# Five one-hot units, gathers spread over the rounds, and a fill of zeros between two gathers

## The diff under test

Two more fields make a fifth one-hot unit, so fifteen units (120 gathers) are left. Its one-hot rows, remainder and last part lie in `w1`, `w2` and reused slots. Of the gathers 18 start at once; the others are spread between the products so that each unit is there eight products ahead of its transposition (about one per 1.14 products up to product 80, then one per two products up to 143). A quad unit is transposed one or two rounds ahead of its first use. A round is `added` if no gather is left at its start, or if its number is odd: that gives rounds 25, 27, 29, 31, 33, 35 and 36 to 47. After each gather but the first nine, GpSimd waits for its last fill and fills 256 columns of `last_z` with zeros.

```diff
--- before.py
+++ after.py
@@ -37,7 +37,10 @@
 
 GATHER_LEAD = 8
 
-GATHERED_FIRST = 24
+
+GATHERED_FIRST = 18
+
+BREATH = 256
 
 
 def pair_index(i, j):
@@ -45,7 +48,7 @@
 
 
 
-HOT_FIELDS = [2, 3, 4, 12, 17, 24, 27, 28]
+HOT_FIELDS = [2, 3, 4, 12, 17, 24, 27, 28, 29, 32]
 HOT_UNITS = len(HOT_FIELDS) // 2
 
 LANES = 128
@@ -99,16 +102,24 @@
 
         self.added = []
         for r in range(self.quad_start[0] + 2, len(self.rounds)):
-            if self.is_quad(r) and self.gather_after[-1] <= ROUND * (r + 1):
+            gathers = any(after >= ROUND * r for after in self.gather_after)
+            if self.is_quad(r) and (not gathers or r % 2):
                 self.added.append(r)
 
     def gather_times(self):
 
 
         parts = 2 * CHUNKS
-        after = [0] * GATHERED_FIRST + list(range(1, parts * (UNITS - HOT_UNITS) - GATHERED_FIRST + 1))
-        for u in range(HOT_UNITS + GATHERED_FIRST // parts, UNITS):
-            assert after[parts * (u + 1 - HOT_UNITS) - 1] + GATHER_LEAD <= self.transposed_at(u)
+        after = [0] * GATHERED_FIRST
+        at, g = 0, GATHERED_FIRST
+        while g < parts * (UNITS - HOT_UNITS):
+
+            steps = [((max(0, self.transposed_at(u) - GATHER_LEAD) - at) / (parts * (u + 1 - HOT_UNITS) - g), u)
+                     for u in range(HOT_UNITS + g // parts, UNITS)]
+            step, u = min(steps)
+            for n in range(parts * (u + 1 - HOT_UNITS) - g):
+                after.append(1 + int(at + step * n))
+            at, g = max(0, self.transposed_at(u) - GATHER_LEAD), parts * (u + 1 - HOT_UNITS)
         return after
 
     def mixed(self, u):
@@ -128,9 +139,7 @@
         if u < HOT_UNITS:
             return 0
         if u >= PAIRED:
-
-            gathered = 2 * CHUNKS * (u + 1 - HOT_UNITS) - GATHERED_FIRST + GATHER_LEAD
-            return max(ROUND * -(-gathered // ROUND), self.transposed_at(u - 1) // ROUND * ROUND + ROUND)
+            return ROUND * (self.first_round(u) - 2 + u % 2)
         return next(d for d, duo in enumerate(self.duos) if u in duo[1:])
 
     def tile_pairs(self, d, half):
@@ -203,11 +212,16 @@
 
         hot = [prod[:, n // 2, n % 2, :].bitcast(BF16) for n in range(PROD_SLOTS)]
         hot += [x[:, u, :].bitcast(BF16) for u in range(HOT_UNITS, UNITS)]
+        hot += [w1[:, b, :].bitcast(BF16) for b in range(NBLK - 1)]
         hot_tables = [prod[:, PROD_SLOTS - 1 - u, :, :] for u in range(HOT_UNITS)]
         hot_ids_sb = [prod[:, PROD_SLOTS - 1 - HOT_UNITS - u // 2, u % 2, :].bitcast(I16) for u in range(HOT_UNITS)]
         hot_rest = [x_quad[:, 2 * u:2 * u + 2, :] for u in range(QUADS)] + [zT[:, 0:2, :]]
-        hot_last = [zT[:, 2 + u, :].bitcast(BF16) for u in range(HOT_UNITS)]
-        assert HOT_UNITS * per_lane <= len(hot) and HOT_UNITS <= len(hot_rest) and 2 + HOT_UNITS < NBLK
+        hot_rest.append(w2[:, :, :].rearrange("p (s k) n -> p s (k n)", s=2))
+        hot_last = [zT[:, 2 + u, :].bitcast(BF16) for u in range(NBLK - 3)] + [w1[:, NBLK - 1, :].bitcast(BF16)]
+
+        assert HOT_UNITS * per_lane <= len(hot) + per_lane
+        assert HOT_UNITS <= len(hot_rest) and HOT_UNITS <= len(hot_last)
+        assert PROD_SLOTS // 2 <= PROD_SLOTS - HOT_UNITS - -(-HOT_UNITS // 2)
 
         h1 = [prod[:, m // 2, m % 2, :] for m in range(M1)]
         h2 = [prod[:, M1 // 2 + m // 2, m % 2, :] for m in range(M2)]
@@ -217,7 +231,7 @@
         z_ps = psum("z_ps", [ROWS, BANK])
         t_ps = psum("t_ps", [ROWS, BANK])
 
-        hot_ps = [y_ps[:, 2, 0, :], y_ps[:, 2, 1, :], y_ps[:, 1, 0, :], t_ps[:, :]][4 - HOT_UNITS:]
+        hot_ps = [y_ps[:, 2, 0, :], y_ps[:, 2, 1, :], y_ps[:, 1, 0, :], y_ps[:, 1, 1, :], t_ps[:, :]]
         h1_ps = [t_ps[:, :], y_ps[:, 0, 0, :], y_ps[:, 0, 1, :], y_ps[:, 1, 0, :]]
         h2_ps = [y_ps[:, 1, 1, :], y_ps[:, 2, 0, :]]
         out_ps = y_ps[0:1, 2, 1, :]
@@ -246,6 +260,7 @@
         y_ready = sem("y_ready")
         prod_ready = sem("prod_ready")
         added = sem("added")
+        breathed = sem("breathed")
         summed = sem("summed")
         z_saved = sem("z_saved")
         last_copied = sem("last_copied")
@@ -315,6 +330,12 @@
                     gathered[:, slot, c, s * DIM:(s + 1) * DIM], None, tables[f][:, :],
                     bass.IndirectOffsetOnAxis(ap=ids_sb[:, c, f:f + 1], axis=0),
                 ).then_inc(unit_gathered[slot], 16)
+                breaths = g - first - GATHERED_FIRST // 2
+                if breaths >= 0:
+
+                    if breaths:
+                        pool.wait_ge(breathed, breaths)
+                    nc.gpsimd.memset(last_z[:, 0:BREATH], 0.0).then_inc(breathed, 1)
 
             first = 2 * CHUNKS * HOT_UNITS
             g = first
@@ -418,7 +439,11 @@
             def one_hot(u, chunks):
                 dve.wait_ge(hot_ids_loaded[u], 16)
                 for q in chunks:
-                    nc.vector.tensor_scalar(hot[per_lane * u + q], hot_ids_sb[u], lane_rows_sb[:, q:q + 1], None,
+                    n = per_lane * u + q
+                    if n == len(hot):
+
+                        dve.wait_ge(hot_picked, 1)
+                    nc.vector.tensor_scalar(hot[n % len(hot)], hot_ids_sb[u], lane_rows_sb[:, q:q + 1], None,
                                             ALU.is_equal).then_inc(hot_ready, 1)
 
             def split_rest(u):
@@ -484,7 +509,7 @@
                     else:
                         weights = upper((hot_tables[u], hot_rest[u])[part])[:, s, q * DIM:(q + 1) * DIM]
                     last = nc.tensor.matmul(hot_ps[u][s * DIM:(s + 1) * DIM, :], weights,
-                                            hot[per_lane * u + q][:, s * BATCH:(s + 1) * BATCH],
+                                            hot[(per_lane * u + q) % len(hot)][:, s * BATCH:(s + 1) * BATCH],
                                             start=q == 0 and part == 0,
                                             stop=q == per_lane - 1 and part == PARTS - 1)
                 return last
```

## The program it belongs to

```python
e = jnp.stack([tbl_f[ids[:, f]] for each of 40 fields f], axis=1)   # 512 x 40 x 64
i_idx, j_idx = np.triu_indices(40, k=1)
viW = jnp.einsum('bpd,pde->bpe', e[:, i_idx, :], W)                 # W: 780 x 64 x 64
z = jnp.einsum('bpe,bpe->bp', viW, e[:, j_idx, :])
h = jnp.concatenate([z, dense_ctx], axis=1)                         # 512 x 796
h = jnp.maximum(h @ W_top1 + b_top1, 0.0)                           # 512
h = jnp.maximum(h @ W_top2 + b_top2, 0.0)                           # 256
y = h @ W_top3                                                      # 512 x 1
```

## The kernel as it stood

| what | value |
|---|---|
| time of the profiled execution | 326.2 us |
| its span | 324.3 us |
| TensorE busy | 314.3 us (97%) |
| VectorE busy | 247.7 us (76%) |
| GpSimd busy | 238.0 us (73%), of it 130.8 us for 128 gathers and 107.0 us for 46 adds |
| TensorE busy from 29.3 to 110 us, and from 110 to 190 us | 80.56 of 80.70 us, and 80.00 of 80.00 us |
| VectorE busy from 29.3 to 110 us, and from 190 to 285.6 us | 64.91 of 80.70 us, and 94.59 of 95.60 us |
| granted clock of TensorE | 1.00 in every stretch |
| the chain that ended last | TensorE 66%, GpSimd 28% (its adds) |

### Profiler output for the unedited kernel

How to read it: one execution, slowest core, us unless ns; L and a number is a source line. 1 busy time by engine, 2 the same in 40 slices (tenths; PEclk the granted TensorE clock), 3 DMA queues, 4 the chain that set the end, 5 groups by cost and what they waited for, 6 DMA issues and landing times.

```text
span 324.3 us, 4219 instructions
## 1 busy us (share of the span) xinstructions
PE 314.3 (97%) x1708; PEld 116.1 (36%) x1708; DVE 247.7 (76%) x235; ACT 61.0 (19%) x99; POOL 238.0 (73%) x178
## 2 busy tenths in 40 slices
PE   3999999999999999999999999999999999989996
PEld 1464333333333333333333333333333333323441
DVE  3996987787887878877778799999999999940000
ACT  0214310600100510003781454000000000000022
POOL 3898777777777777765566999999999999950000
DMA  6970323223248232321222212221221000000000
GB/s 145 354 229 16 94 59 93 59 61 92 61 138 303 60 95 57 90 61 50 84 63 57 75 32 65 66 58 39 67 65 56 1 2 0 2 0 5 11 0 0
DMA packets 14451, 23.22 MB, mean 72 GB/s; under 512 B 3553, under 2 KB 4577, under 8 KB 14306
## 3 DMA queue, kind: packets, MB, share of 16 engines
q1 hardware_dynamic: 7842, 13.96, 14.8%
q0 software_dynamic: 4096, 4.20, 5.4%
q10 hardware_dynamic: 2496, 4.81, 4.4%
HBM read 22.83 MB, written 0.00 MB: 70 GB/s over the span
## 4 chain that ended last, share of the span: by engine, by line
PE 66%; POOL 28%; DVE 2%; DMA 1%; POOLq 1%; issue 0%; ACT 0%; ACTq 0%
PE y_ps L545 32%; POOL prod L330 28%; PE z_ps L566 15%; PE y_ps L576 5%; PE y_ps L486 4%; PE t_ps L521 3%; PE y_ps L615 2%; PE t_ps L576 2%; PE t_ps L486 2%; DMA lane_rows_sb<-lane_rows 1%; DVE prod L473 1%; DVE prod L421 1%; POOLq L174 1%; PE y_ps L621 1%; DVE x_quad L428 0%
## 5 line engine op out<-in xcount | busy, mean ns | idle before, releaser
L545 PE MATMUL y_ps<-x,w 64*128 64x512 f32 x780 | 183.5, 605 | 0.1
L314 POOL DMA_INDIRECT gathered<-in_tbl,ids_sb x128 | 130.8, 1022 | 49.4 <-issue 30.6
L473 DVE TENSOR_TENSOR prod<-y_ps,x 128x1024 f32<-128x1024 f32 x89 | 103.3, 1217 | 27.3 <-PE y_ps L545 25.7
L473 DVE TENSOR_TENSOR prod<-y_ps,x_quad 128x1024 f32<-128x1024 f32 x96 | 110.7, 1216 | 5.6 <-PE y_ps L545 3.7
L330 POOL TENSOR_TENSOR prod<-prod 128x1024 f32<-128x1024 f32 x46 | 107.0, 2360 | 0.3
L545 PEld LDWEIGHTS y_ps<-x,w 64*128 64x128 f32 x780 | 70.0, 186 | 103.0 <-issue 77.4
L566 PE MATMUL z_ps<-prod,select 128*32 128x512 f32 x596 | 74.5, 600 | 1.3 <-POOL prod L330 1.3
L566 PEld LDWEIGHTS z_ps<-prod,select 128*32 128x32 f32 x596 | 14.4, 108 | 54.2 <-issue 38.3
L358 ACT COPY x<-t_ps 128x512 f32<-128x512 f32 x17 | 10.0, 586 | 106.5 <-PE t_ps L521 101.7
L379 ACT COPY x_mix<-x 64x512 f32<-64x512 f32 x40 | 24.7, 617 | 0.7
L385 ACT COPY zT<-z_ps 128x512 f32<-128x512 f32 x6 | 3.5, 586 | 104.6 <-PE z_ps L566 104.6
(11 more groups left out here) (34 smaller groups left out, 64.7 us busy)
## 6 DMA issues: line engine op xcount, KB each, us to landing
w<-w_rows SPq DMA_DIRECT2D x48, 256.0 KB, 2.7
gathered<-in_tbl,ids_sb POOLq DMA_INDIRECT x128, 2.4
w<-w_rows ACTq DMA_DIRECT2D x1, 1792.0 KB, 7.9
prod<-in_tbl ACTq DMA_DIRECT2D x6, 256.0 KB, 8.0
prod<-hot_ids SPq DMA_DIRECT2D x4, 256.0 KB, 6.1
prod<-in_tbl ACTq DMA_DIRECT2D x4, 128.0 KB, 3.1
w<-w_rows ACTq DMA_DIRECT2D x1, 512.0 KB, 9.4
w<-w_rows SPq DMA_DIRECT2D x1, 192.0 KB, 2.4
```

Of the source, the lines that this page charges most:

```text
L314: nc.gpsimd.indirect_dma_start(gathered[:, slot, c, s * DIM:(s + 1) * DIM], None, tables[f][:, :], bass.IndirectOffsetOnAxis(ap=ids_sb[:, ...
L473: nc.vector.tensor_tensor(prod[:, d % PROD_SLOTS, :, :], y_ps[:, d % DUO_SLOTS, :, :], factor, ALU.mult).then_inc(prod_ready, 1)
L545: last = nc.tensor.matmul(y_ps[:, d % DUO_SLOTS, half, :], w[rows, r % W_SLOTS, d % ROUND, :], x[rows, units[half], :], start=True, stop=True)
```

## Forecast, written ahead of the run

TensorE was taken as the limit where the change acts, with GpSimd's adds ending last from 195 us. Start +6, transposition -0.59 and five rounds +4.2 gave +9.6, about 335.7 us; fills +4 led to 339.5 us, range 333 to 347.

## Timing with the edit

Slower: a run takes 3.1% more time than it did.

The changed kernel takes 336.81 us (median of eight runs, 336.69 to 337.0) against 326.06 us before: a ratio of 1.0314, 95% interval 1.0282 to 1.0346. It is 10.75 us slower. The granted clock of TensorE was 1.00 in both profiled executions.

A forecast was written before the change was run, and what follows sets the result against it.

The forecast's parts named there:

- A fifth unit makes the start 6 us longer: One-hot start: 48 more TensorE matmuls (5.35 us) beside VectorE's eight comparisons and two subtractions (6.4 us); the slower sets it, +6 us.
- The unit saves a transposition, 0.59 us: TensorE's transpositions of gathered units: the fifth one-hot unit leaves one fewer, taking 0.59 us off the time.
- Five rounds at 0.83 us that TensorE sums in full again, +4.2 us: Rounds from 25: added rounds fall from 23 to 18, each lost one costing TensorE 0.83 us, +4.2 us.
- Fills make GpSimd late in rounds 25 to 35, and TensorE waits, +4 us: Rounds 25 to 35: GpSimd's gathers and adds take 63 us against TensorE's 55; the sums' two-round lag hides half, +4 us.
- The way to a faster end that it named: Rounds 0 to 24: spread gathers shorten each by over 0.4 us from 5.48, ending at about 325 us; chance of faster 0.05.

## Afterwards

### Why the prediction was nearly right, and where it was not

The kernel became 10.75 us slower (326.06 to 336.81 us) because its first product starts later and because TensorE sums five more rounds in full; no round became shorter. The main part is the longer one-hot start, in which VectorE's comparisons and TensorE's matmuls pick the rows of the small tables: with the fifth unit alone, gathers as before and no fills, the kernel took 331.54 us against 326.44, +5.1 us, and all of it was the start (first product at 34.37 us in place of 29.27), with the rounds unchanged at 258.63 us. The second part is that GpSimd adds the products of 18 rounds in place of 23: with that, and the gathers spread, the rounds took 4.18 us more. The third is that fills run beside VectorE's comparisons in the start: taking away only those saved 1.3 us. The three add up to 10.6 us.

The prediction was 339.5 us, 333 to 347, slower. Its terms add up to 339.7. Point by point:

- A fifth unit makes the start 6 us longer, set by VectorE's eight comparisons and two subtractions at 6.4 us: right in kind, too high by 0.9 us. The unit alone made it 5.1 us longer. On the chain these ten instructions took VectorE 5.45 us, because each begins before the record of the one ahead of it ends, and TensorE's 48 more matmuls, 5.35 us, were level with them. That the first product of the changed kernel came 6.16 us later (35.43 us against 29.27) looks like the forecast's 6, but the rest of it lies with the fills and the scatter of the start.
- The unit saves a transposition, 0.59 us: wrong in effect. The rounds with fifteen gathered units took 258.63 us, with sixteen 258.67. The saved one stood among the first duos (a duo is two products of TensorE and one of VectorE), where TensorE follows VectorE: the first sums begin 13.15 us after the first product with either.
- Five rounds at 0.83 us that TensorE sums in full again, +4.2 us: right. They cost 4.18 us, 0.84 each. With six more such rounds, and GpSimd having 12 adds less, the rounds grew by 5.08 us, 0.85 each.
- Fills make GpSimd late in rounds 25 to 35, and TensorE waits, +4 us: this is the step that failed. TensorE's list of waits has none for an add before the last sum, and that one is 1.2 us with or without fills. Without any fill the rounds took 262.81 us against 262.87. A gather with its fill took 1.44 us and not 1.6, because the gap behind a gather shrank from 0.30 to 0.17 us; so 22 gathers and six rounds of adds came to about 22 x 1.44 + 28 = 60 us, not 63. TensorE's share was more than the 55 us it was set against: two transpositions of 0.59 us stand in these rounds too. GpSimd was not behind until late: at 194, 205 and 216 us it still stood idle for 0.5 to 0.6 us until VectorE had a product ready. From there on it went from one piece of work to the next, as it did in the kernel before from 195 us, and TensorE, whose sums trail the products by two rounds, did not have to wait for it.
- What the prediction left out: fills slow the comparisons of the start. Their mean in the last unit's stretch was 542 to 615 ns beside fills and 477 to 478 ns without, the longest into `x` 754 ns. With the first nine fills dropped and 102 kept the kernel took 335.52 us, as with none (335.49 us).
- The way to a faster end that it named, rounds 0 to 24 shortened by the spread gathers, did not come: a round kept its 3.63 us of products and 1.85 us of sums.

Without the 4 us of waiting the forecast's terms come to +9.6 us, close to the measured 10.75. Part of that is luck: the unit was priced 0.9 us too high, which about covers the 0.6 us of a saving that did not come, and 1.3 us for the fills in the start were missing.

The Trainium skill, page "SBUF — State Buffer", section "Who interferes with whom", says that VectorE in its two-port modes, which `tensor_scalar` can enter when its operands allow it, and GpSimd take turns at a shared pair of ports, each holding it for a whole instruction. The trace agrees: the comparisons are `tensor_scalar`, a comparison grew by up to 276 ns beside fills of 326 ns, and some fills grew to 501 ns. That the pair of ports is the reason was not tried apart, and the trace does not say which mode the comparisons ran in.

That the chain ran over GpSimd's adds for 58 us did not make GpSimd's load the cause. TensorE's and GpSimd's rounds are nearly equal there, 3.63 + 1.00 and about 4.64 us, and the chain names the one that ended a hair later. With 12 of GpSimd's adds taken away, and their sums given to TensorE, the time rose by 5.4 us.

### What to carry to other kernels

When two engines are equally long in a stretch, work that one of them stops doing for the other comes back at the other's full price: five rounds whose products GpSimd no longer added cost TensorE 0.84 us each. Count what the full engine has to do, round by round, and do not let the chain's name for the stretch mislead you.

Work moved to the start, where nothing else runs beside it, is paid in full unless what it replaces lies on the path later. Here the fifth unit cost 5.1 us, and the eight gathers that it replaced were ones that TensorE never waited for.

Small filler work on GpSimd was free in the rounds (102 fills, no difference) and cost 1.3 us beside VectorE's comparisons (nine fills), so look at which instruction it runs beside.

To price a run of short instructions, take the time between their starts, not the sum of their durations: the fifth unit's ten on VectorE took 5.45 us and not 6.4.

### What was not expected of the hardware

- A fill of 256 columns between two gathers lengthened their pace by 0.19 us only (1.25 to 1.44 us), though it lasts 0.33 us: the gap ahead of the next gather fell from 0.30 to 0.17 us.
- VectorE's comparison of 128x1024 int16 numbers takes 477 ns, and up to 754 ns beside GpSimd's fills. Its subtraction of two operands in SBUF (1212 ns) in the same stretch did not change.
- GpSimd's gathers are long too while the one-hot start runs. In the kernel before, those up to 30 us had a mean of 1702 ns, against 945 ns in the rounds; what holds them up was not tried:

```profile
L314 POOL DMA_INDIRECT gathered<-in_tbl,ids_sb x13 | 22.1, 1702 | 8.1 <-DMA ids_sb<-ids_rows 4.4 <-issue 3.7
```

- With four units, spread gathers and no fills the executions lay up to 4 us apart (330.06 to 333.98 us), with five units and no fills within 0.3 us (335.37 to 335.61 us). The profiled execution of the first had one gather landing late for its transposition, 2.0 us; whether that alone makes the spread is open.
